# Two buffers for the pairs' small reciprocals, the seventh pair's sums moved in the order, and the gate computed in three pieces

**Profiler page.** How to read it: one execution, slowest core, us unless ns; L and a number is a source line. 1 busy time by engine, 2 the same in 40 slices (tenths; PEclk the granted TensorE clock), 3 DMA queues, 4 the chain that set the end, 5 groups by cost and what they waited for, 6 DMA issues and landing times.

```text
span 151.8 us, 3237 instructions; the slowest of 8 cores (149.9 to 151.8 us)
## 1 busy us (share of the span) xinstructions
PE 145.1 (96%) x1166; PEld 102.8 (68%) x1166; DVE 105.2 (69%) x281; ACT 97.1 (64%) x189; POOL 90.9 (60%) x89
## 2 busy tenths in 40 slices
PE   6998999999999999999999999999999999999980
PEld 4666777565778846875785678698658769357540
DVE  1763898459997699579889887675767812026983
ACT  3388677991798992868677478898596669320000
POOL 7258000009670967005968996599998999792252
PEclk9999999999999999999999999999999999999998
DMA  4899000000000000000020200002003000202201
GB/s 117 187 283 324 32 4 2 1 17 0 6 0 19 4 0 18 0 0 4 19 74 6 82 5 1 6 19 70 4 8 80 4 0 20 70 5 70 69 4 69
DMA packets 6523, 6.49 MB, mean 43 GB/s; under 512 B 3020, under 2 KB 4588, under 8 KB 6508
## 3 DMA queue, kind: packets, MB, share of 16 engines
q1 hardware_dynamic: 6076, 5.90, 13.7%
q10 hardware_dynamic: 432, 0.39, 0.7%
HBM read 5.41 MB, written 0.29 MB: 38 GB/s over the span
## 4 chain that ended last, share of the span: by engine, by line
PE 69%; DMA 16%; SPq 4%; DVE 4%; ACT 2%; issue 2%; POOL 1%
PE pair L624 17%; PE z_ps L648 14%; PE pair L607 9%; DMA early<-wqkv 5%; PE pair L634 5%; DMA recip<-sums_wide 4%; PE pair L503 4%; DMA recip_rows<-recip 4%; PE pair L512 3%; PE pair L508 3%; PE pair L572 3%; PE pair L594 2%; PE pair L573 2%; PE pair L574 2%; DMA tokens<-recip_rows 2%; PE pair L658 2%
## 5 line engine op out<-in xcount | busy, mean ns | idle before, releaser
L470 POOL TENSOR_TENSOR acc<-acc,prob 128x768 f32<-128x768 f32 (+5 forms) x44 | 52.2, 1185 | 9.0 <-DVE prob L938 4.9
L793 ACT ACTIVATE prob<-pair 128x896 f32<-128x896 f32 (+4 forms) x48 | 36.8, 815 | 18.0 <-PE pair L634 17.7
L648 PE MATMUL z_ps<-prob,vals 128*64 128x256 f32 (+7 forms) x240 | 32.0, 405 | 0.0
L648 PEld LDWEIGHTS z_ps<-prob,vals 128*64 128x64 f32 x240 | 15.4, 136 | 14.6 <-issue 10.2
L463 POOL COPY acc<-prob 128x128 f32<-128x128 f32 x8 | 2.3, 291 | 34.9 <-DVE prob L938 34.2
L913 DVE CUSTOM_DVE_ANT_0 pair<-pair,consts_sb,part_max 128x256 f32<-128x256 f32 (+1 forms) x32 | 18.4, 623 | 6.2 <-PE pair L607 6.1
L920 DVE TENSOR_REDUCE part_max<-pair 128x2 f32<-128x1024 f32 x16 | 19.4, 1222 | 4.5 <-PE pair L607 4.5
L712 ACT ACTIVATE less_max<-turned 4x128 fp32r<-4x128 f32 x64 | 19.7, 308 | 2.6 <-DVE turned L983 1.7
L938 DVE SCALAR_TENSOR_TENSOR prob<-prob,seen_ps 128x128 f32<-128x128 f32 (+1 forms) x56 | 14.9, 296 | 9.2 <-ACT prob L793 9.2
L624 PE MATMUL pair<-q_hi,k_hi 64*128 64x448 f32 (+7 forms) x128 | 21.0, 315 | 0.0
L624 PE MATMUL pair<-q_lo,k_hi 64*128 64x448 f32 (+7 forms) x128 | 20.8, 311 | 0.0
(11 more groups left out here) (103 smaller groups left out, 248.0 us busy)
## 6 DMA issues: line engine op xcount, KB each, us to landing
tokens<-recip_rows SPq DMA_DIRECT2D x14, 128.0 KB, 3.0
early<-wqkv SPq DMA_DIRECT2D x3, 384.0 KB, 9.5
wo_sb<-wo SPq DMA_DIRECT2D x1, 512.0 KB, 9.6
less_max<-less_max SPq DMA_DIRECT2D x8, 51.0 KB
tokens<-x ACTq DMA_DIRECT2D x2, 128.0 KB, 3.8
tokens<-x SPq DMA_DIRECT2D x2, 128.0 KB, 3.5
early<-w SPq DMA_DIRECT2D x1, 256.0 KB, 6.0
early<-wqkv SPq DMA_DIRECT2D x1, 256.0 KB, 7.2
```

Source lines behind the costliest of these rows:

```text
L470: nc.gpsimd.tensor_tensor(a[:, :, q0:OWN], a[:, :, q0:OWN], prob[:, slot % RING, :, col:col + queries_of(j)], ALU.add)\
L648: last = mm(bank[lo_half(h), q0 % bank_queries(p):q0 % bank_queries(p) + q1 - q0], vals[(p // 2) % 2][:, j, (p % 2) * P + h * DH:(p % 2) * ...
L793: nc.scalar.activation(prob[:, slot % RING, :, 0:width], pair_of(e)[:, :, 0:width], ACT.Exp)\
```

**Old kernel.**

| what | value |
|---|---|
| time, median of 3 | 153.08 us (152.92 to 153.31) |
| profiled execution, its own time | 153.81 us |
| its span, slowest core (7) | 151.8 us |
| spans of cores 0 to 7 | 151.4, 150.3, 149.9, 151.1, 150.8, 150.5, 150.1, 151.8 us |
| granted TensorE clock, mean of each core | 0.996 to 1.000 |
| TensorE matmuls busy, core 7 | 145.1 us (96%) |
| VectorE, ScalarE, GpSimd busy, core 7 | 105.2, 97.1, 90.9 us |
| chain that ended last | PE 69%, DMA 16%, SPq 4%, DVE 4%, ACT 2%, issue 2%, POOL 1% |

**Reference program.**

```python
def _L0_attn_ref(x, W_K, W_Q, W_V, W_O):
    k = jnp.einsum('ihd,bpd->biph', W_K, x)          # 16 heads of 64, 1024 tokens, width 128
    q = jnp.einsum('ihd,bpd->biph', W_Q, x)
    v = jnp.einsum('ihd,bpd->biph', W_V, x)
    scores = jnp.einsum('biph,biqh->biqp', k, q)
    ...                                              # causal mask
    attn = jax.nn.softmax(scores_masked / np.sqrt(d_head), axis=-1)
    z = jnp.einsum('biph,biqp->biqh', v, attn)
    ...
    return jnp.einsum('df,bqf->bqd', W_O, z_flat)
def _L0_ffn_ref(hidden_states, W1, b1, W2, b2):
    h = jax.nn.relu(jnp.einsum('bsh,hi->bsi', hidden_states, W1) + b1)
    return jnp.einsum('bsi,ih->bsh', h, W2) + b2
x = L0_attn_x                                        # (4, 1024, 128)
xn = _layernorm(x, axis=-1)
s = _L0_attn_ref(xn, L0_attn_W_K, L0_attn_W_Q, L0_attn_W_V, L0_attn_W_O)
g = _silu(_L0_ffn_ref(xn, L0_ffn_W1, L0_ffn_b1, L0_ffn_W2, L0_ffn_b2))
x = x + s * g
```

**Patch.**

`recip`, the 128 x 8 buffer that RA fills, RR inverts in place and RB writes out, becomes two buffers, used in turn by pairs. RA.6 moves ahead of RC.5 in SyncE's order. G, which was three operations on 512 columns, becomes G.0 (add 1), placed in VectorE's order behind pair 1's first B; G.1 (invert columns 0 to 255), behind the last M; and G.2 (invert columns 256 to 511, then multiply), behind RL.0. RR.6 now stands between G.1 and RL.0, and LZ.1 ahead of LP.

```diff
     "dve": [
-        "B.0.5 T.0 Q.2 K.1.0 K.1.1 K.2.1 K.2.0 Q.1 B.1.0 M.0.0 M.0.1 B.1.1 M.0.2 B.1.2 B.1.3 B.1.4 M.0.3 B.1.5 T.1 M.0.4",
+        "B.0.5 T.0 Q.2 K.1.0 K.1.1 K.2.1 K.2.0 Q.1 B.1.0 G.0 M.0.0 M.0.1 B.1.1 M.0.2 B.1.2 B.1.3 B.1.4 M.0.3 B.1.5 T.1 M.0.4",
...
-        "M.6.4 M.6.5 T.7 M.7.0 M.7.1 RR.4 M.7.2 RR.5 M.7.3 M.7.4 M.7.5 RL.0 RR.6 G RL.1 LZ.0 LP LZ.1 LO.0 LO.1",
+        "M.6.4 M.6.5 T.7 M.7.0 M.7.1 RR.4 M.7.2 RR.5 M.7.3 M.7.4 M.7.5 G.1 RR.6 RL.0 G.2 RL.1 LZ.0 LZ.1 LP LO.0 LO.1",
     "sp": [
-        "RC.4 RA.5 RB.5 RC.5 RA.6 RB.6 RC.6",
+        "RC.4 RA.5 RB.5 RA.6 RC.5 RB.6 RC.6",
...
-        recip = sb("recip", [P, 2 * OWN // P])
+        recip = [sb(f"recip{i}", [P, 2 * OWN // P]) for i in (0, 1)]
...
                     sp.wait_ge(sums_free, p + 1)
-                    sp.dma_start(recip[:, :], sums_wide[0:P:32, :]).then_inc(sums_in, 16)
+                    sp.dma_start(recip[p % 2][:, :], sums_wide[0:P:32, :]).then_inc(sums_in, 16)
...
-                    sp.dma_start(recip_rows[p % 2].rearrange("h (m c) -> (h m) c", m=P // 2), recip[:, :])\
+                    sp.dma_start(recip_rows[p % 2].rearrange("h (m c) -> (h m) c", m=P // 2),
+                                 recip[p % 2][:, :])\
                       .then_inc(r_out, 16)
...
                 if e[0] == "RR":
                     p = e[1]
                     dve.wait_ge(sums_in, 16 * (p + 1))
-                    nc.vector.reciprocal(recip[:, :], recip[:, :]).then_inc(recip_done, 1)
+                    nc.vector.reciprocal(recip[p % 2][:, :], recip[p % 2][:, :]).then_inc(recip_done, 1)
...
                 if e[0] == "LP":
-                    dve.wait_ge(gate_chain, 3)
+                    dve.wait_ge(gate_chain, 4)
                     dve.wait_ge(most_summed, 1)
...
                 if e[0] == "G":
-                    dve.wait_ge(*freed(("W2",)))
-                    nc.vector.tensor_scalar(sig[:, :], sig[:, :], 1.0, None, ALU.add).then_inc(gate_chain, 1)
-                    dve.wait_ge(gate_chain, 1)
-                    nc.vector.reciprocal(sig[:, :], sig[:, :]).then_inc(gate_chain, 1)
-                    dve.wait_ge(gate_chain, 2)
-                    nc.vector.tensor_tensor(gate[:, :], gate[:, :], sig[:, :], ALU.mult).then_inc(gate_chain, 1)
+                    n = e[1]
+                    if n == 0:
+                        dve.wait_ge(*freed(("W2",)))
+                        nc.vector.tensor_scalar(sig[:, :], sig[:, :], 1.0, None, ALU.add).then_inc(gate_chain, 1)
+                    if n == 1:
+                        dve.wait_ge(gate_chain, 1)
+                        nc.vector.reciprocal(sig[:, 0:HALF], sig[:, 0:HALF]).then_inc(gate_chain, 1)
+                    if n == 2:
+                        dve.wait_ge(gate_chain, 1)
+                        nc.vector.reciprocal(sig[:, HALF:OWN], sig[:, HALF:OWN]).then_inc(gate_chain, 1)
+                        dve.wait_ge(gate_chain, 3)
+                        nc.vector.tensor_tensor(gate[:, :], gate[:, :], sig[:, :], ALU.mult).then_inc(gate_chain, 1)
```

**Forecast.** The end was taken as TensorE's last work, then a short chain of VectorE, GpSimd and output transfer. A 0.43 us gain on cores like 7, next to none on 3, became 0.25 to 0.3: 153.08 to 152.8 us, range 152.3 to 153.3.

**Outcome.** About level: a run takes 0.47% less time than it did.

The kernel with the change took 152.78 us (median of 20 runs, 152.26 to 154.81). The kernel before, run beside it, took 153.79 us in the median of 20. The ratio is 0.9953, 95% interval 0.9935 to 0.9971, so the change takes 0.47% off. Of 153.8 us that is 0.7 us, between 0.45 and 1.0; the two medians lie 1.0 us apart.

A forecast was written before the change was run, and what follows sets the result against it.

The forecast's parts named there:

- The path of the seventh pair gains 1.5 to 2.5 us: Pair 6's sums before O.6: RA.6 issued up to 4.15 us earlier, RB.6 still behind RC.5; chain estimated 1.5 to 2.5 us earlier.
- TensorE can use only a little of that, since O.6 idled 0.61 us: TensorE's tail on the slowest core: little of pair 6's earlier chain is usable, as O.6 idled only 0.61 us.
- The gate's product LP starts when O.5 ends: VectorE's tail: with the gate's reciprocals out of the way, its product starts at O.5's end, not at 146.22 us.
- The first addition, put early, costs nothing: Gate's addition on 512 columns, placed where VectorE idled 0.88 us: should cost nothing.
- The way to 153.6 us: G.0 delays M.0.0 and B.1.1, TensorE's buffers come free about 0.5 us later: 153.6 us; chance of slower 0.10.
- A core like 7 gains 0.43 us: Tail of a core with pair 6 late: last GpSimd addition at 148.03 instead of 148.46 us, gaining 0.43 us.
- A core like 3 gains next to nothing: Tail of a core with pair 6 in time: its product already waited for O.5, so next to no gain.
- The slowest core is sometimes of one kind and sometimes of the other, so 0.25 to 0.3 us: Whole program: slowest core varies in kind and the profiled execution was slower than the median, so 0.25 to 0.3 us gained.

**Why the prediction was right in direction and range, and too small in its gain.**

The main cause of the 0.47% is that the sums of pair 6, the seventh pair, no longer come late to TensorE. Its projection O.6 can start 3.54 us after the start of O.2, and is called late where it starts later. In the profiled executions of the kernels with the transfer RA.6 behind the broadcast RC.5 (before; only the gate cut and LZ.1 put ahead of LP; the whole change with that transfer put back), the projection O.6 was late on 13 of 24 cores. In those with the transfer ahead of it (the whole change twice; only the two buffers with RA.6 and RR.6 moved; these with LZ.1 put ahead of LP) it was late on 1 of 32. A late O.6 costs about the same whatever VectorE does: the span ended 5.4 to 5.5 us after the start of O.6 on the two latest cores before (5.7 on the other two), and 5.4 to 5.5 us after it on all five late cores with only the gate cut and LZ.1 put ahead of LP. With everything changed but RA.6's place, the ratio was 0.9988 (0.996 to 1.0017); with all of it, 0.9953 (0.9935 to 0.9971) and, a second time, 0.994 (0.9916 to 0.9964). The mean span of all cores was 150.55 us without RA.6's new place and 150.29 with it, 0.26 us less, good to 0.2 us. (That kernel without it also makes VectorE wait for RR.6, and the gate's product LP came late on two of its eight cores.)

Point by point:

- *The path of the seventh pair gains 1.5 to 2.5 us.* Right. Its normalisation Z.6 started on average 2.21 us after the projection O.2 before, and 0.59 us after it with the change: 1.6 us. The transfer RA.6 itself is ahead by more, but RB.6, now right behind the broadcast RC.5, took 2.35 to 4.08 us to land instead of 1.4.
- *TensorE can use only a little of that, since O.6 idled 0.61 us.* Right as a mechanism: O.6 now starts 3.54 us after O.2 on every core, where it was 4.32 on the two latest. The idle time understates it, as O.6 itself is 0.78 us earlier.
- *The gate's product LP starts when O.5 ends.* Right: 3.81 us after O.2 on all eight cores, with 2.75 us of idle time ahead of it on the slowest core.
- *The first addition, put early, costs nothing.* Right: it took 0.42 us in VectorE's idle stretch, and the time from pair 0's sum products to O.2 stayed at 96.1 to 96.2 us. The way to 153.6 us, by which it would hold up TensorE, did not occur.
- *A core like 7 gains 0.43 us.* This term was mis-sized: the stretch from O.2 to the end went from 9.81 to 8.99 us on that core, 0.8 us. The 0.43 us were read from the start of the last GpSimd addition (148.46 against 148.03), but the span ends with the later of two output transfers, and on a late core that is ScalarE's, which waits for VectorE's last addition. The kernel before already showed it, first on core 7 and then on core 3, whose TensorE ran level with it:

```profile
148.81 0.42 DVE L975 TENSOR_TENSOR z_last<-pair,xq_sb 128x256 f32<-128x256 f32 x1
...
148.06 0.42 DVE L975 TENSOR_TENSOR z_last<-pair,xq_sb 128x256 f32<-128x256 f32 x1
```

  That is 0.75 us between them. The addition began 6.82 us after O.2 on core 7 before and 6.01 after it with the change, 0.81 us earlier.
- *A core like 3 gains next to nothing.* Nearly right: it gained 0.1 us. LZ.1 had stood behind LP, and TensorE's last product waited 0.29 us for it. With LZ.1 ahead, VectorE's last addition starts 6.01 us after O.2 instead of 6.09 on cores where O.6 is in time. The output transfer that lands last there is the SyncE queue's; it was issued 6.80 us after O.2 in both kernels and landed at 8.60 instead of 8.67.
- *The slowest core is sometimes of one kind and sometimes of the other, so 0.25 to 0.3 us.* This weighting failed too, by about as much as the term. The time is the maximum of eight cores, and late cores are over-represented in it: before, four of the eight profiled cores had a late O.6, and in all three profiled executions with RA.6 behind RC.5 the slowest core was a late one. The prediction took about two thirds of 0.43 us; two thirds of 0.8 would have been about 0.5 us (an estimate). Over the timed runs the mean span of all cores fell by 0.39 us (150.68 to 150.29) and that of the slowest core by 0.82 (151.75 to 150.93).
- The predicted 152.8 us and the measured 152.78 agree by luck, as two errors cancelled: the gain was too small, and it was taken from 153.08 us, the median of three runs, where all twenty runs of the kernel before have theirs at 153.79. The most likely outcome was named as within 0.3%; it was faster by 0.47%.

How the parts share it: the two buffers with the moved RA.6 and RR.6 alone gave 0.29 us of the mean over all cores, the cut of the gate with the earlier LZ.1 alone 0.13, and both 0.39. The second of these is within its scatter of 0.16 us. By the time alone the two parts can't be ranked: both ratios were 0.9971, with intervals of 0.3% to each side. What the cut of the gate adds once LZ.1 stands first is open: with the gate whole, the ratio was 0.995 (0.9915 to 0.9986), and three of eight cores had stretches from O.2 to the end of 9.3 to 9.6 us where the others had 9.0 to 9.15. It does take away that hazard, told below.

What made pair 6 late on some cores and not on others lies in the traces in good part. The reciprocals' write to HBM (RB.5, 4 KB) took 1.38 to 1.42 us from issue to landing on 33 of the 56 cores of the seven profiles, and 1.74 to 3.22 us on the other 23. The profiler's records show one load of instructions of 16 KB on every core between 131 and 137 us, on a DMA queue of its own and 0.9 to 1.4 us long. It overlapped RB.5 on exactly those 23 cores and on none of the 33. On core 7 before, RB.5 was under way from 133.01 to 136.23 us, and the profile of its DMA queues for 132.9 to 136.3 us has the load (packets, MB, share of 16 engines):

```profile
q8 instruction: 1, 0.02, 2.1%
```

It began at 133.96 and ended at 135.10, and the last packets of RB.5 moved only from 135.08 on. Likewise, all 22 issues of the SyncE queue after 100 us that took over 0.7 us overlapped an instruction load. No run moved the load, so the tie is a coincidence in time without exception, and not an experiment. Open is why the last output landed 0.1 to 0.3 us later on some cores with the same last addition, as on core 4 with the two buffers and the moved RA.6 and RR.6 alone (9.44 us against 9.1); no instruction load overlapped it.

**What to carry to other kernels.**

Where the time is the slowest of several cores, look at the same stretch on every core and size a change by the cores that are late, not by the mean of late and undisturbed ones. In an issue queue that works in order, put a transfer whose data are ready ahead of one that still waits. The second buffer is what allows it. The slack it buys is worth as much as the disturbances that it absorbs, less what the transfers lose by standing closer together (here RB.6, 1 us and more). Then follow the gain along both of two parallel ends to the last transfer of the program. Move the consumer of the early data (here the inversion RR.6) only together with its transfer: with the inversion moved ahead and its transfer not, VectorE stood before it for 3.73 us on one core.

**What the runs showed of the hardware that was not expected.**

VectorE's addition of a scalar to 128 x 512 floats took 0.36 to 0.42 us by itself, little over half of the 0.69 us of a product of two such buffers. It took 1.44 us where a GpSimd multiplication of 1.27 us had begun 0.11 us before it (core 0 of the kernel with two buffers, RA.6, RR.6 and LZ.1 moved and the gate whole), and 1.47 us on core 6 of the kernel before, where the multiplication had begun 0.09 us earlier. It ended about 0.3 us after the multiplication each time: it waited for it in full. Where the two began within 0.1 us and the addition kept its length (cores 0, 2, 3 and 7 of the kernel before), the multiplication was the longer one, 1.41 to 1.51 us instead of 1.27. VectorE's reciprocals of 3.35 us kept their length beside the same GpSimd work. The Trainium skill, "SBUF — State Buffer", section "Who interferes with whom", says that a `tensor_scalar` in a mode that uses both ports and a GpSimd instruction can't run together, and that the one issued second is blocked until the first ends. By that rule, the trace agrees: 137.66 + 1.27 = 138.93 us is the end of the multiplication, and the addition ended at 139.21. With G.0 placed at 31 us, before GpSimd's first sum, it took 0.42 us on all sixteen cores of the two profiles of the change.

Loads of instructions, which the kernel does not issue itself, go with slow transfers. A write of 4 KB that met one of 16 KB took 1.74 to 3.22 us on 23 cores, and 1.38 to 1.42 us on the 33 that met none. The same write issued right behind a broadcast took 2.3 to 4.2 us (RB.6, all 32 cores of the kernels with RA.6 ahead), with or without such a load.

On every core and in every profiled kernel, 96.1 to 96.2 us passed between L.0 and O.2. The scatter between cores, about 2 us, came from the first 46 us and the last 10.
